# Gated delta layer: block-inverse products of two batches in turn in opposite halves of the array, and one projection split between them

## What was changed

- On each level the products of batches 0 and 1, and of 2 and 3, are issued in turn, unit by unit. Where the result has 64 rows, the even batch writes partitions 0 to 63 and the odd one 64 to 127 of one PSUM bank (the pair's even bank for first products, its odd bank for second products of levels 1 and 2), that is, opposite column halves of the array.
- Level 0's second product, with a contraction over 64 rows, takes the upper row half of the array for even batches and the lower for odd ones. U_second and Xs0 have 128 partitions for that, and U_second is loaded by 16 transfers in place of 4 (a quarter of the size each).
- Level 2 contracts over 64 rows in place of 128.
- First products are waited for and released by pairs of batches; level 0's copy on VectorE takes a pair in one instruction (2 of 128x256 in place of 4 of 64x256).
- The fourth projection block of the next turn is split: its first half (contraction chunk 0) comes between level 0's first and second products, its second half behind the second ones.

```diff
--- before.py
+++ after.py
@@ -40,7 +40,7 @@
     c[:, C_LT:C_LT + P] = row > col
     c[:, C_ONE:C_ONE + P] = 1.0
     c[:, C_NEG:C_NEG + P] = np.where(col < row, -1e30, 0.0)
-    c[:, C_MT:C_MT + P // 2] = row // OUTER[0] == np.arange(P // 2) // OUTER[0]
+    c[:, C_MT:C_MT + P // 2] = row % (P // 2) // OUTER[0] == np.arange(P // 2) // OUTER[0]
     c[:, C_BD:C_BD + P] = row // LIN_DH == col // LIN_DH
     return c
 
@@ -221,10 +221,10 @@
 
         U, UTs = sb("U", [P, NU, P]), [sb(f"UT{s}", [P, NU, P // 2]) for s in OUTER]
 
-        U_second = sb("U_second", [P // 2, NU, P // 2])
-
-
-        Xs = [sb("Xs0", [P // 2, NU, P])] + [sb(f"Xs{s}", [P, NU, P // 2]) for s in OUTER[1:]]
+        U_second = sb("U_second", [P, B // 2, UC, P // 2])
+
+
+        Xs = [sb("Xs0", [P, B // 2, UC, P])] + [sb(f"Xs{s}", [P, NU, P // 2]) for s in OUTER[1:]]
         vn0, vn0s, rhs1, out_x = (sb(n, [P, B, GQA, P]) for n in ("vn0", "vn0s", "rhs1", "out_x"))
 
 
@@ -266,7 +266,8 @@
         blk_stored, inv_stored, ut_loaded = sem("blk_stored"), sem("inv_stored"), sem("ut_loaded")
         blk_loaded, blk_done, u_zero, u_loaded, ut_done = (
             sem(n) for n in ("blk_loaded", "blk_done", "u_zero", "u_loaded", "ut_done"))
-        packed, x_ready, xs_ready, y_ready, u_ready = (sem(n) for n in ("packed", "x_ready", "xs_ready", "y_ready", "u_ready"))
+        packed, x_ready, xs_ready, y_ready, u_ready, x_seen = (
+            sem(n) for n in ("packed", "x_ready", "xs_ready", "y_ready", "u_ready", "x_seen"))
         w0_ready, vn0_ready, vn0s_ready, r1_ready, rhs1_ready, w1_ready = (
             sem(n) for n in ("w0_ready", "vn0_ready", "vn0s_ready", "r1_ready", "rhs1_ready", "w1_ready"))
         seen_ready, seen_done, vn1_ready, o1_ready, ox_ready, os_ready = (
@@ -307,6 +308,12 @@
 
             return ps[:, 4 + b, i * (P // 2):(i + 1) * (P // 2)]
 
+        def side(b):
+
+            return slice(b % 2 * (P // 2), (b % 2 + 1) * (P // 2))
+
+        XS_OF_TURN, XS_BEFORE = 2 + 2 * B, (0, 2, 2 + B)
+
 
         ab = ps[:, 4, :].rearrange("p (t n) -> p t n", t=NT)
         suf = ps[:, 4, 0:NT * HV].rearrange("p (t n) -> p t n", t=NT)
@@ -347,8 +354,11 @@
                     sp.dma_start(UTs[0][r * INNER:(r + 1) * INNER, :, half(r)], blocks_out[r, :, 1].rearrange("u j i -> j u i"))\
                         .then_inc(ut_loaded, 16)
                 for r in range(1, BLK, 2):
-                    sp.dma_start(U_second[half(r), :, half(r)], blocks_out[r, :, 0].rearrange("u j i -> j u i"))\
-                        .then_inc(u_loaded, 16)
+                    for w in range(2):
+                        at = slice(w * (P // 2) + half(r).start, w * (P // 2) + half(r).stop)
+                        of = blocks_out[r, :, 0].rearrange("(p w i) j n -> w j p i n", w=2, i=UC)[w]
+                        for pair in range(B // 2):
+                            sp.dma_start(U_second[at, pair, :, half(r)], of[:, pair]).then_inc(u_loaded, 16)
                 sp.wait_ge(u_zero, t + 1)
                 for r in range(BLK):
                     at = slice(r * INNER, (r + 1) * INNER)
@@ -414,15 +424,16 @@
                     done = pe.transpose(cum_rows[:, t * P:(t + 1) * P], parts[:, t, :, :].rearrange("p m n -> p (m n)"), k.c(C_ID))
                 done.then_inc(rows_turned, 1)
 
-            def project(t, ct):
-
-                if ct >= 2:
+            def project(t, ct, chunks=range(KT)):
+
+                if ct >= 2 and 0 in chunks:
                     pe.wait_ge(raw_done, t * 4 + ct - 1)
-                for c in range(KT):
+                for c in chunks:
                     for h in range(2):
                         done = pe.matmul(ps[:, 2 * (ct % 2) + h, :], w_in[:, c, ct * P:(ct + 1) * P],
                                          k.xT[:, c, h * 512:(h + 1) * 512], start=c == 0, stop=c == KT - 1)
-                done.then_inc(proj_ready, 1)
+                if KT - 1 in chunks:
+                    done.then_inc(proj_ready, 1)
 
             def norms(t):
 
@@ -490,40 +501,60 @@
                     pe.matmul(bank(b, 2 * P), kq[q][:, 2 * b + 1, 0, :], kq[q][:, 2 * b + 1, :, :], start=True, stop=True)\
                         .then_inc(kk1_ready, 1)
 
-            def level(t, n):
-
-
-
-                at = t * (B * LV) + n * B + 1
-                at_ut = t * (B * (LV - 1)) + (n - 1) * B + 1
+            def times_first(t, n):
+
+
+
+                at_ut = t * (B * (LV - 1)) + (n - 1) * B
                 top, low = slice(0, P // 2), slice(P // 2, P)
                 if n == 0:
                     pe.wait_ge(ut_loaded, t * (8 * BLK) + 8 * BLK)
                 if n < LV - 1:
                     pe.wait_ge(packed, t * (LV - 1) + n + 1)
-                for b in range(B):
+                for pair in range(B // 2):
                     if n == 0:
-                        pe.wait_ge(x_added, t * B + b + 1)
+                        pe.wait_ge(x_added, t * B + 2 * pair + 2)
                     else:
-                        pe.wait_ge(ut_done, at_ut + b)
+                        pe.wait_ge(ut_done, at_ut + 2 * pair + 2)
+                    if n == LV - 1:
+                        pe.sem_inc(x_seen, 1)
                     for i in range(UC):
-                        u = b * UC + i
-                        if n < LV - 1:
-                            done = pe.matmul(half_tile(b, i)[top], B_second[n][:, u, :], UTs[n][:, u, :], start=True, stop=True)
-                        else:
-                            done = pe.matmul(half_tile(b, i)[low], Bm[:, u, low], UTs[n][:, u, :], start=True, stop=True)
+                        for b in (2 * pair, 2 * pair + 1):
+                            u = b * UC + i
+                            if n < LV - 1:
+                                done = pe.matmul(half_tile(2 * pair, i)[side(b)], B_second[n][:, u, :], UTs[n][:, u, :],
+                                                 start=True, stop=True)
+                            else:
+                                done = pe.matmul(half_tile(2 * pair, i)[side(b + 1)], Bm[top, u, low], UTs[n][top, u, :],
+                                                 start=True, stop=True)
                     done.then_inc(x_ready, 1)
+
+            def times_second(t, n):
+
+
+
+                at = t * XS_OF_TURN + XS_BEFORE[n]
+                low = slice(P // 2, P)
                 if n == 0:
-                    pe.wait_ge(u_loaded, t * (24 * BLK) + 24 * BLK)
-                for b in range(B):
-                    pe.wait_ge(xs_ready, at + b)
+                    pe.wait_ge(u_loaded, t * (48 * BLK) + 48 * BLK)
+                for pair in range(B // 2):
+                    pe.wait_ge(xs_ready, at + (pair + 1 if n == 0 else 2 * pair + 2))
+                    if n == LV - 1:
+                        pe.sem_inc(x_seen, 1)
                     for i in range(UC):
-                        u = b * UC + i
-                        if n == 0:
-                            done = pe.matmul(half_tile(b, i), Xs[n][:, u, :], U_second[:, u, :], start=True, stop=True)
-                        else:
-                            done = pe.matmul(half_tile(b, i)[top], Xs[n][:, u, :], halves(U[:, u, :], n, 1), start=True, stop=True)
-                    done.then_inc(y_ready, 1)
+                        for b in (2 * pair, 2 * pair + 1):
+                            u = b * UC + i
+                            if n == 0:
+                                done = pe.matmul(half_tile(b, i), Xs[n][side(b), pair, i, :], U_second[side(b), pair, i, :],
+                                                 start=True, stop=True)
+                            elif n < LV - 1:
+                                done = pe.matmul(half_tile(2 * pair + 1, i)[side(b)], Xs[n][:, u, :], halves(U[:, u, :], n, 1),
+                                                 start=True, stop=True)
+                            else:
+                                done = pe.matmul(half_tile(2 * pair + 1, i)[side(b)], Xs[n][low, u, :], U[low, u, low],
+                                                 start=True, stop=True)
+                            if i == UC - 1:
+                                done.then_inc(y_ready, 1)
 
             def solve(t, q, more):
 
@@ -597,15 +628,22 @@
             def turn(t, q, more):
                 if more:
                     pe.wait_ge(w_loaded, t * 16 + 32)
-                    for ct in range(4):
+                    for ct in range(3):
                         if ct < 2:
                             pe.wait_ge(v_ready, t * 4 + 2 * ct + 2)
                         project(t + 1, ct)
-                level(t, 0)
-                level(t, 1)
+                times_first(t, 0)
+                if more:
+                    project(t + 1, 3, (0,))
+                times_second(t, 0)
+                if more:
+                    project(t + 1, 3, (1,))
+                times_first(t, 1)
+                times_second(t, 1)
                 if more:
```

(34 more changed lines are left out.)

## What the kernel has to compute

```python
mixed_qkv = silu(causal_conv1d((x @ W_qkv).transpose(0, 2, 1), conv_w))   # the projection
...
attn = -(einsum('bhcid,bhcjd->bhcij', k_beta, key) * decay_mask)
attn = where(upper, 0.0, attn)
def correction_step(i, a):
    row = a[..., i, :]
    return a.at[..., i, :].set(row + einsum('...j,...jk->...k', row, a))
attn = fori_loop(1, chunk_size, correction_step, attn)     # the inverse of (I - attn)
attn = attn + eye(chunk_size)
value_corrected = einsum('bhcij,bhcjd->bhcid', attn, v_beta)
k_cumdecay = einsum('bhcij,bhcjd->bhcid', attn, k_beta * exp(g)[..., None])
...   # scan over the chunks, gated RMS norm, projection out, layer norm
```

## Where the time went without the edit

| what | value |
|---|---|
| median of 3 runs | 2067.27 us |
| the profiled execution's span | 2065.9 us |
| the 16 turns of the delta layer | about 80 to 1146 us of it, 71 us each |
| PE busy in the span | 1916.7 us (93%) |
| DVE busy | 1308.1 us (63%) |
| ACT busy | 1032.4 us (50%) |
| one turn, 649 to 720 us: PE / DVE / ACT busy | 69.99 / 57.81 / 50.10 us |
| granted TensorE clock, 640.8 to 645 us | 1.00 |
| the same, 645 to 651 us | 0.63 falling to 0.50 |
| the same, 653.5 to 661 us | 1.00 |

### One profiled run, no edit

The page is one execution under the profiler, slowest core; times in us unless marked ns, Lnnn a source line. Parts: engine busy times, 40 slices in busy tenths (PEclk is TensorE's granted clock), DMA queues, the critical chain, the costliest instruction groups (busy, mean ns, idle before and its releaser), DMA issues. The chain is left out here.

```text
span 2065.9 us, 30819 instructions
## 1 busy us (share of the span) xinstructions
PE 1916.7 (93%) x10628; PEld 1415.7 (69%) x10628; DVE 1308.1 (63%) x3273; ACT 1032.4 (50%) x2418; POOL 147.4 (7%) x124
## 2 busy tenths in 40 slices
PE   6899999999999999999998657999998899999897
PEld 3668776877787778767876535777775566666654
DVE  5788787778887878788787584222224444444545
ACT  5676676677676767776674402222223333333311
POOL 1011101110111111011101001000000000000000
PEclk8999999999999999999998768999999999999999
DMA  2111111011011101110111004100000000000010
GB/s 84 31 17 26 33 37 28 14 34 38 14 29 33 37 15 27 34 38 12 27 26 21 31 0 151 39 0 0 0 1 21 29 13 21 13 18 13 3 54 28
DMA packets 131784, 56.31 MB, mean 27 GB/s; under 512 B 107584, under 2 KB 117152, under 8 KB 131360
## 3 DMA queue, kind: packets, MB, share of 16 engines
q1 hardware_dynamic: 131616, 54.23, 10.5%
HBM read 46.85 MB, written 7.34 MB: 26 GB/s over the span
## 5 line engine op out<-in xcount | busy, mean ns | idle before, releaser
L423 PE MATMUL ps<-xT,w_in 128*128 128x512 f32 x512 | 226.9, 601 | 14.8 <-DMA w_in<-in_w_in 7.2
L423 PEld LDWEIGHTS ps<-xT,w_in 128*128 128x128 f32 x512 | 97.6, 193 | 134.6 <-issue 126.3
L1346 PE MATMUL ps<-m_w,xT 128*128 (+1 forms) x576 | 184.6, 464 | 0.0
L1426 DVE SCALAR_TENSOR_TENSOR m_mid<-m_sg,m_comb_cur,ps 128x176 f32<-128x176 f32 x144 | 50.9, 395 | 162.9 <-PE ps L1346 162.9
L905 DVE SCALAR_TENSOR_TENSOR conv<-raw,conv_cur,conv 128x1020 f32<-128x1020 f32 (+2 forms) x96 | 121.2, 1276 | 45.6 <-ACT conv L682 43.3
L1346 PEld LDWEIGHTS ps<-m_w,xT 128*128 128x128 f32 x576 | 105.1, 192 | 47.0 <-issue 2.0
L905 DVE SCALAR_TENSOR_TENSOR vT<-raw,conv_cur,vT 128x1020 f32<-128x1020 f32 (+2 forms) x96 | 135.2, 1409 | 2.3
L1791 ACT ACTIVATE x_pT<-ps 128x512 f32<-128x512 f32 x64 | 38.2, 597 | 179.2 <-PE ps L1714 179.2
L449 PE MATMUL ps<-w_z,xT 128*128 128x256 f32 x512 | 126.4, 379 | 0.0
L1382 ACT ACTIVATE m_midT<-ps 128x384 f32<-128x384 f32 x72 | 35.4, 491 | 167.3 <-PE ps L1354 167.3
L577 PE MATMUL ps<-w_out,E 128*128 128x256 f32 x512 | 116.1, 380 | 0.0
(11 more groups left out here) (295 smaller groups left out, 4168.3 us busy)
## 6 DMA issues: line engine op xcount, KB each, us to landing
w_in<-in_w_in SPq DMA_DIRECT2D x16, 512.0 KB, 4.5
m_w<-in_m_w SPq DMA_DIRECT2D x9, 704.0 KB, 4.0
w_z<-in_w_in SPq DMA_DIRECT2D x16, 256.0 KB, 3.1
w_out<-in_w_out SPq DMA_DIRECT2D x16, 256.0 KB, 3.0
d_blocks_out<-blk_uu SPq DMA_DIRECT2D x16, 256.0 KB, 2.9
x_w_in<-in_x_w_in SPq DMA_DIRECT2D x8, 384.0 KB, 3.0
f_raw<-in_f_w SPq DMA_DIRECT2D x8, 384.0 KB, 3.1
m_w<-in_m_w SPq DMA_DIRECT2D x9, 256.0 KB, 4.0
```

Of the source, the lines that this page charges most:

```text
L423: done = pe.matmul(ps[:, 2 * (ct % 2) + h, :], w_in[:, c, ct * P:(ct + 1) * P], k.xT[:, c, h * 512:(h + 1) * 512], start=c == 0, stop=c == ...
L1346: done = pe.matmul(ps[:, 2 * half + t % 2, 0:2 * I], k.xT[:, c, t * P:(t + 1) * P], w1[:, n, c, half * 2 * I:(half + 1) * 2 * I], start=c ...
```

## Forecast, written ahead of the run

It took level 0's second product, waiting for its loads, and the VectorE and ScalarE chain behind it to set the time: 2.9 us later less 2 us, +0.9 per turn, +14 us over 15 turns, plus a little: 2083 us, 2035 to 2120.

## On the chip

New time over old: 1.0665, so slower.

The kernel after takes 2203.49 us (median of 4 runs, 2199.72 to 2207.26), the kernel before 2064.49 us beside it: a ratio of 1.0665, 95% interval 1.0637 to 1.0694. It is 6.7% slower, 139 us. The forecast was 2083 us, with 2035 to 2120 as its range.

The account below looks back on a forecast made before the run.

Parts of the forecast that it names:

- The transfers delay level 0's second product: SyncE's queue before level 0's second product: twelve more issues, estimated 4.5 us, start it 2.0 to 3.7 us later, say 2.9.
- The chain behind the product gets 2 us shorter: VectorE and ScalarE copies and transposes behind level 0's second product: faster products and removed waits take 2 us off 16.
- The low clock "a little" extra: TensorE idling before the loads at a lower clock: a little added on top of +14 us over 15 turns.
- The strongest way to the other side: U_second loads: smaller transfers issue in about 0.3 us each, fit the spare time, gain 2 us per turn; faster: chance 0.27.
- The split fills time in which VectorE works: Projection block, 3.5 us per turn, moved between and behind level 0's halves: with faster products, 3 to 4 us less per turn.

## Review

### Why the prediction was wrong

The main cause of the 139 us is the loading of `U_second` by sixteen transfers in place of four, by the delay of their issues and by the low TensorE clock behind the wait that they make. The kernel before with nothing but the sixteen transfers took 2175.7 us, 109 us more than the 2066.6 of the kernel before; the changed kernel with twelve of the sixteen left out took 2106.8 us, 97 less than its 2203.5. The rest is the pairs with opposite halves, which alone cost 34 us (2100.3 us), and the split of the projection block: 16.5 us with the sixteen transfers (2187.0 us with the block whole) and 6.5 without the twelve added ones, where the runs of one kernel lay up to 13 us apart.

**The transfers delay level 0's second product: right, and a little too small.** The forecast saw that all transfers go through one queue, that the product waits for the last, and that only 0.8 to 2.5 us were spare (over the first 15 turns 0.1 to 3.3 us, once 6.9). It estimated that quarter-size transfers would issue faster, 4.5 us more in all, and a product 2.0 to 3.7 us later, say 2.9. They did not issue faster: sixteen took 7.5 to 8.8 us, 0.47 to 0.55 each against 0.48 for the large ones, so 5.6 to 6.8 us more. From the issue that stores the inverted blocks to the start of the product went 17.7 us on average over the first 15 turns, in place of 14.4: 3.4 us more. The Trainium skill, page "DMA: Bandwidth & Descriptors", section "Issuing engines are not separate DMA queues", says that the time to initiate a transfer is usually small relative to the transfer. One by one they are near that here, about 0.5 us to issue and 1.6 us from issue to landing; but the transfers overlap and the issues do not, so for sixteen in a row the issues set the time.

**The chain behind the product gets 2 us shorter: this is the step that failed.** The forecast took 2 us off the chain from level 0's second product to `solve`, for the faster products and the removed waits. It got 3.1 us longer, 18.3 us on average in place of 15.2. The products did get shorter. Level 0's first one went from 2.08 to 1.15 us, its second from 3.8 or more to 2.00 us, at full clock (in the kernels that leave out the twelve added transfers, or that fill the wait). The Trainium skill, page "TensorE: Matmul & The Clock Gate", Part 3 on packing small matmuls, has products in different tiles of the array run side by side, and by these times the trace agrees. But in the changed kernel the second product ran at a granted clock of 0.50 and took 3.67 us, behind an idle time of 5.5 us; the half projection block behind it took 3.78 us and not 1.98. That is 1.7 + 1.8 = 3.5 us a turn at half clock within the chain, and `solve`'s first product, just behind it, took 3.6 us and not 2.05, 1.6 us more. ScalarE passes most of the 3.5 us on: it starts its copies of level 1 only behind its evacuation of the split block, 11.0 us after the product in place of 8.0. With fourteen unread matmuls a turn put into TensorE's waits the changed kernel took 2151.8 us, 52 us less. The second product and the half block took 2.00 and 1.98 us, and the chain 15.4 us in place of 18.3. So the low clock is shown to cost at least that; `solve` stayed slow. And the 2 us are not there at full clock either: with the pairs alone and the clock held through level 1 by unread matmuls, the chain took 14.7 us, 0.5 less than the 15.2 of the kernel before.

**The low clock "a little" extra: the term that was mis-sized.** The forecast read the low clock in the table of the kernel before (0.63 falling to 0.50 within level 1) and put about 2 us, of its 2083, on the added idle time. It is at least the 52 us above. In the kernel before with the sixteen transfers alone, one turn shows the price: the wait itself is 2.9 us, and the product behind it takes 7.08 us in place of 3.8 to 4.6.

**The strongest way to the other side, 2037 us when the loads fit into the spare time:** refuted. Without the twelve added transfers and with the block whole the loads were late only in the first and the last turn, and the kernel took 2100.3 us. Faster products did not make a faster kernel: TensorE waited for VectorE in level 1 instead (1.45 and 0.94 us in the turn looked at), the clock fell, and `solve` and the norms product paid (3.7 and 3.6 us in place of 2.05 and 1.95). From the second product to `solve` took 16.3 us in nearly every turn, against 14.3 to 16.3 in all turns but the last before, although the products of level 0 took half the time. Seven unread matmuls per turn in those waits made that kernel 22 us faster, 2078.2 us. What stays open is the remaining 15 us above the kernel before (2063.5 us beside it). They lie behind the chain: from `solve` to the next second product took 55.2 us in place of 54.1, with the unread matmuls and without. `solve` at half clock, about 1.6 us a turn over 16 turns, would be 26 us and so enough. But a run in which `solve` is fast with the pairs was not made, and neither was one with level 2's shorter contraction undone, the level in which the clock falls there.

**The split fills time in which VectorE works: right at full clock, wrong at the clock that it got.** In the changed kernel its second half took 3.78 us at half clock. VectorE's last transpose of level 0 ended at 722.1 us and the half block at 723.2, so level 1 waited for TensorE. At full clock, with the wait filled, the half block took 1.98 us and it was TensorE that waited for VectorE behind it. ScalarE, too, got its input for the last evacuation later, 7.4 us after the product began in the turn shown, 3.1 us in the kernel before.

### What to carry to other kernels

Where a step waits for a row of small transfers on one queue, count the issues, not the bytes: here 0.5 us each, whether 4 or 16 KB. A layout that needs four times as many pieces must find that time first. A shorter product gave next to nothing here, as another engine set the pace behind it. So ask who waits for the shortened product, and price the idle time that it leaves by what the next products take at the lower clock, which the table of stages shows.

### What was not expected of the hardware

- Work that nobody reads made two kernels faster: 22 us for seven matmuls a turn, 52 us for fourteen.
- A float32 pass of 64 columns took 65 ns (2.08/32) with all in one column half and 36 ns (1.15/32) in opposite halves; level 0's second product, 64 rows by 128 columns, 118 ns or more (3.78/32) in one row half and 62 ns (2.00/32) in opposite ones. At clock 0.50 the latter were 221 ns (7.08/32) and 115 ns (3.67/32).
- The clock did not fall only behind a full stop: in the pairs-only kernel TensorE was still busy 1.34 of 2.80 us, in pieces, when it went from 0.96 to 0.50.
